# Where the running maxima are put into rows, and which queues bring the experts' weights, in an attention and mixture-of-experts kernel

**Trace summary.** How to read it: one execution, slowest core, us unless ns; L and a number is a source line. 1 busy time by engine, 2 the same in 40 slices (tenths; PEclk the granted TensorE clock), 3 DMA queues, 4 the chain that set the end, 5 groups by cost and what they waited for, 6 DMA issues and landing times.

```text
span 157.6 us, 3585 instructions; the slowest of 8 cores (155.0 to 157.6 us)
## 1 busy us (share of the span) xinstructions
PE 147.8 (94%) x1155; PEld 106.8 (68%) x1155; DVE 114.4 (73%) x417; ACT 97.9 (62%) x224; POOL 63.9 (41%) x115
## 2 busy tenths in 40 slices
PE   7998996699999999999999999999999997999992
PEld 2366886595655556566665576557767996999992
DVE  6798979849969889999589869923223378975572
ACT  6847764449876665567666667687865756422320
POOL 7796211299963548530023114325126367200000
PEclk9999999779999999999999999999999999999999
DMA  3675998121200003100000000000000000010001
GB/s 90 149 291 184 239 324 284 61 73 62 69 21 2 8 27 86 33 8 4 10 0 0 8 7 0 0 12 0 2 4 0 2 4 0 0 37 0 0 2 33
DMA packets 5260, 8.42 MB, mean 53 GB/s; under 512 B 618, under 2 KB 4458, under 8 KB 4858
## 3 DMA queue, kind: packets, MB, share of 16 engines
q1 hardware_dynamic: 5098, 7.87, 16.1%
q10 hardware_dynamic: 144, 0.33, 0.8%
HBM read 4.99 MB, written 0.26 MB: 33 GB/s over the span
## 4 chain that ended last, share of the span: by engine, by line
PE 79%; POOL 5%; issue 5%; DVE 4%; DMA 3%; ACT 3%; DVEq 0%; POOLq 0%
PE ps L1381 14%; PE ps L1257 14%; PE ps L1299 13%; PE ps L1319 11%; PE ps L1403 9%; PE ps L1282 3%; DMA xs<-x 3%; PE ps L1209 3%; POOL rs L620 2%; PE ps L1283 2%; PE ps L1143 1%; PE ps L1220 1%; ACT qop L1000 1%; PE ps L1329 1%; PE ps L1180 1%
## 5 line engine op out<-in xcount | busy, mean ns | idle before, releaser
L1078 ACT ACTIVATE probs<-ps 128x512 f32<-128x512 f32 (+1 forms) x80 | 41.5, 555 | 13.1 <-PE ps L1299 12.4
L819 DVE CUSTOM_DVE_ANT_0 unread<-ps,hidden_s 128x512 bf16<-128x512 f32 (+1 forms) x64 | 36.5, 619 | 6.6 <-PE ps L1257 6.3
L1257 PE MATMUL ps<-kop,qop 128*128 128x512 f32 (+1 forms) x96 | 33.6, 400 | 1.8 <-ACT qop L1000 1.4
L1299 PE MATMUL ps<-qop,kop 128*128 128x512 f32 (+1 forms) x80 | 29.8, 403 | 0.3 <-ACT probs L1078 0.2
L675 POOL TENSOR_SCALAR_AFFINE_SELECT probs<-probs 64x256 f32<-64x256 f32 x32 | 12.9, 411 | 36.9 <-ACT probs L1078 36.4
L1257 PEld LDWEIGHTS ps<-kop,qop 128*128 128x128 f32 x96 | 17.2, 192 | 8.9 <-DVE rowmax L819 4.1
L819 DVE CUSTOM_DVE_ANT_0 unread<-ps,hidden_s,first_max 128x256 bf16<-128x256 f32 (+1 forms) x32 | 18.8, 613 | 4.1 <-PE ps L1257 3.8
L1319 PE MATMUL ps<-probs,vop 128*9 128x256 f32 (+3 forms) x384 | 20.1, 327 | 0.0
L1381 PE MATMUL ps<-h_head,w_head 128*128 128x256 f32 x64 | 19.6, 306 | 0.2 <-DVE shared L937 0.2
L1299 PEld LDWEIGHTS ps<-qop,kop 128*128 128x128 f32 x80 | 14.3, 188 | 5.8 <-ACT probs L1078 3.2
L1381 PE MATMUL ps<-h_head,w_rest 128*128 128x256 f32 x64 | 18.0, 282 | 0.0
(11 more groups left out here) (136 smaller groups left out, 246.9 us busy)
## 6 DMA issues: line engine op xcount, KB each, us to landing
w_s<-w SPq DMA_DIRECT2D x3, 1024.0 KB, 10.6
kop<-parts SPq DMA_DIRECT2D x12, 128.0 KB, 2.6
hidden_s<-later_params SPq DMA_DIRECT2D x1, 964.5 KB, 6.9
xs<-x SPq DMA_DIRECT2D x4, 128.0 KB, 4.3
kop<-probs SPq DMA_DIRECT2D x1, 512.0 KB, 7.7
mix_s<-mix_params ACTq DMA_DIRECT2D x1, 323.5 KB, 4.3
qop<-maxrows SPq DMA_DIRECT2D x8, 32.0 KB
yo<-shared SPq DMA_DIRECT2D x4, 64.0 KB, 2.3
```

Of the source, the lines that this page charges most:

```text
L819: v.tensor_tensor_reduce(out=unread[n % 2][:, 0:end - at], in0=max_b[n % MAX_BANKS][:, 0:end - at], in1=hidden[:, SEQ - W * (t + 1) + at:S ...
L1078: a.activation(probs_of(m)[:, i:i + n, at:at + w], exp_b[e % EXP_BANKS][:, 0:n * w].rearrange("p (i q) -> p i q", i=n), ACT.Exp, scale=SCALE)\
L1257: t_.matmul(max_b[n % MAX_BANKS][:, 0:end - at], queries_of(g, i, slice(t * P, (t + 1) * P)), keys_of(g, i, slice(at, end)), start=True, s ...
L1299: t_.matmul(to, kop[:, g, (j + s) * P:(j + s + 1) * P].bitcast(F32R), qop[:, g, i:i + n, h * HALF + first:(h + 1) * HALF].bitcast(F32R), s ...
```

**Starting point.**

| | before |
|---|---|
| time, median of 3 runs | 159.71 us |
| profiled execution, its own time | 159.34 us |
| its span, slowest core | 157.6 us |
| TensorE busy | 147.8 us (94%) |
| VectorE busy | 114.4 us (73%) |
| ScalarE busy | 97.9 us (62%) |
| GpSimd busy | 63.9 us (41%) |
| chain that ended last | TensorE 79%, GpSimd 5%, issue 5%, VectorE 4% |

**Reference program.**

```
x = x + mix(layernorm(x))              # (exp(-q^2/2)*exp(-k^2/2)) summed per head, times v, times Wo
h = layernorm(x) * s1 + t1
scores = einsum('bqhd,bkhd->bhqk', h@wq, h@wk); masked where key > query
x = x + (softmax(scores/sqrt(8)) @ (h@wv)) @ wo + bo
h = layernorm(x) * s2 + t2
weight = softmax over the top 2 of h@gate_w, zero for the other experts
x = x + sum_e weight_e * (silu(h@w1[e]) * (h@w2[e])) @ w3[e]
```

**Patch.** VectorE instead of ScalarE makes the rounded heads and the rests of the maxima, so TensorE needs two plain transposes for each context where it had two float32 matmuls and two of a rounded operand `relief`, which is gone with its identity `identr`. `w1` and `w2` are issued on ScalarE's queue after its unit `signs`, `w3` on SyncE's queue later, ahead of the late half's residual. The memsets of the blind rows go from GpSimd to VectorE. Many estimated durations and three constants of `work_order()` are new, which gives other orders. The diff, cut to its core (the other lines change estimates, such as `turn` from 0.3 to 0.22 and `q_spread` from 0.6 to 0.9, and the tables of units):

```diff
-FILL_FIRST, CHUNK_FIRST = 18.0, 1.0
-EASE = 0.1
+FILL_FIRST, CHUNK_FIRST = 18.0, 3.0
+EASE = 0.0
...
     pool("consts", 0, 2.9)
-    pool("blind", 0, 1.5)
-    pool("ones", 0, 1.1)
+    pool("ones", 0, 0.8)
     pool("zero_queries", 0, 1.75)
-    dve("zero_queries", 1, 4.0)
+    dve("zero_queries", 1, 3.2)
+    dve("blind", 0, 1.2)
...
+    unit("act", "w_loaded", 0, 1.2, 10.0, ("signs", 0))
     for n in range(EXPERTS):
-        act("w_heads", n, 0.55, ("x_loaded", NC - 1), *if_(n == 0, ("v_out", NC - 1)))
+        act("w_heads", n, 0.55, ("w_loaded", 0), *if_(n == 0, ("v_out", NC - 1)))
     for n in range(2 * EXPERTS):
         pool("w_rests", n, 0.68, ("w_heads", n // 4 * 2 + n % 2), *if_(n == 0, ("x1_normal", NC - 1)))
...
+        if h == 1:
+            sp("down_loaded", 0, 0.45, 5.0, ("residual_moved", 0), ("max_placed", NG - 1))
         sp("residual_moved", h, 1.8, 2.3, ("residual", 3 * h + 2), ("max_placed", NG - 1))
...
-        act("max_spread", c, 0.35, ("maximum", LAST_MAX[c]), *if_(c >= 2, ("turn_max", c - 2)))
-        pe("turn_max", c, 0.4, ("max_spread", c), *if_(c == 0, ("q_place", NC - 1)))
-        act("max_rows", c, 0.35, ("turn_max", c), *if_(c >= 2, ("max_placed", c - 2)))
+        dve("max_spread", c, 0.25, ("maximum", LAST_MAX[c]), *if_(c >= 2, ("turn_max", c - 2)))
+        pe("turn_max", c, 0.17, ("max_spread", c), *if_(c == 0, ("q_place", NC - 1)))
+        act("max_rows", c, 0.28, ("turn_max", c), *if_(c >= 2, ("max_placed", c - 2)))
         sp("max_placed", c, 0.45, 2.2, ("max_rows", c))
...
-                        sp.wait_ge(sem("mix_params_loaded"), 16)
-                        sp.wait_ge(sem("later_params_loaded"), 16)
-                        for n, w in enumerate((w1, w2)):
-                            sp.dma_start(w_s[n][:, :, :], w).then_inc(w_in[n], 16)
-                        sp.dma_start(w3_s[:, :, :, :], w3).then_inc(sem("down_loaded"), 16)
+                def down_loaded(_):
+                    sp.dma_start(w3_s[:, :, :, :], w3).then_inc(sem("down_loaded"), 16)
...
-                def blind(_):
-                    g_.memset(blind_queries, MASKED).then_inc(sem("blind_made"), 1)
-                    g_.memset(blind_keys, 0.0).then_inc(sem("blind_made"), 1)
-
...
-                    g_.tensor_copy(identr[:, :].bitcast(F32R), ident[:, :])
                     for e in range(EXPERTS):
...
-                for some in spread + relief:
+                for some in spread:
                     v.memset(some[:, :, :], 0.0).then_inc(sem("spread_cleared"), 1)
...
+                def blind(_):
+                    v.memset(blind_queries, MASKED).then_inc(sem("blind_made"), 1)
+                    v.memset(blind_keys, 0.0).then_inc(sem("blind_made"), 1)
...
+                def max_spread(c):
+
+                    g, h = CONTEXTS[c]
+                    parted = sem("max_parted")
+                    dve.wait_ge(sem("maximum"), LAST_MAX[c] + 1)
+                    if c >= 2:
+                        dve.wait_ge(sem("turn_max"), c - 1)
+                    else:
+                        dve.wait_ge(sem("spread_cleared"), c + 1)
+                    places = spread[c % 2][:, :, :].rearrange("p t (i x) -> p t i x", i=HG)
+                    head, rest = places[:, :, :, 0], places[:, :, :, SHARE]
+                    own_max = rowmax[:, g, :, tiles_of(h)].rearrange("p i t -> p t i")
+                    v.tensor_copy(head.bitcast(F32R), own_max).then_inc(parted, 1)
+                    dve.wait_ge(parted, c + 1)
+                    v.tensor_tensor(rest, own_max, head, ALU.subtract).then_inc(sem("max_spread"), 1)
...
+                def w_loaded(_):
+
+                    act.wait_ge(sem("later_params_loaded"), 16)
+                    for n, w in enumerate((w1, w2)):
+                        a.dma_start(w_s[n][:, :, :], w).then_inc(w_in[n], 16)
...
-                def max_spread(c):
-                    g, h = CONTEXTS[c]
-                    act.wait_ge(sem("maximum"), LAST_MAX[c] + 1)
-                    if c >= 2:
-                        act.wait_ge(sem("turn_max"), c - 1)
-                    else:
-                        act.wait_ge(sem("spread_cleared"), c + 3)
-
-                    def places(b):
-                        return b[c % 2][:, :, :].rearrange("p t (i x) -> p t i x", i=HG)
-                    own_max = rowmax[:, g, :, tiles_of(h)].rearrange("p i t -> p t i").unsqueeze(3)
-                    a.copy(places(spread)[:, :, :, 0:SHARE + 1:SHARE], own_max.to_broadcast([P, TH, HG, 2]))
-                    a.mul(places(relief)[:, :, :, SHARE:SHARE + 1].bitcast(F32R), own_max, -1.0).then_inc(sem("max_spread"), 1)
...
                 def turn_max(c):
                     pe.wait_ge(sem("max_spread"), c + 1)
-                    if c == 0:
-                        pe.wait_ge(sem("ones"), 1)
                     misc_free(("turn_max", c))
                     for t in range(TH):
-                        to = misc[0:MAX_ROWS, t * P:(t + 1) * P]
-                        t_.matmul(to, spread[c % 2][:, t, 0:MAX_ROWS], ident[:, :], start=t == 0, stop=False)
-                        last = t_.matmul(to, relief[c % 2][:, t, 0:MAX_ROWS].bitcast(F32R), identr[:, :].bitcast(F32R),
-                                         start=False, stop=t == TH - 1)
+                        last = t_.transpose(misc[0:MAX_ROWS, t * P:(t + 1) * P], spread[c % 2][:, t, 0:MAX_ROWS], ident[:, :])
                     last.then_inc(sem("turn_max"), 1)
```

More of the change, by code:

```diff
@@ L163, in work_order @@
         pool("x_bias", c, 0.67, ("x_normal", c))
-        pe("turn", c, 0.3, ("x_normal", c), *if_(c, ("turned", c - 1)))
+        pe("turn", c, 0.22, ("x_normal", c), *if_(c, ("turned", c - 1)))
         act("turned", c, 0.3, ("turn", c), *if_(c >= 2, ("values", c - 2), ("forms", c - 2)))
@@ L180, in work_order @@
         dve("x1_normal", c, 0.52, ("x1_root", c), *if_(c >= 2, ("turn1", c - 2)))
-        pe("turn1", c, 0.3, ("x1_normal", c), *if_(c, ("turned1", c - 1)))
+        pe("turn1", c, 0.22, ("x1_normal", c), *if_(c, ("turned1", c - 1)))
         act("turned1", c, 0.46, ("turn1", c), *if_(c >= 2, ("v", c - 2)))
-        pe("k", c, 0.68, ("turned1", c), *if_(c, ("k_rests", c - 1)))
+        pe("k", c, 0.7, ("turned1", c), *if_(c, ("k_rests", c - 1)))
         pe("v", c, 0.45, ("turned1", c), ("k", c), ("v_out", c - 1) if c else ("values_out", NC - 1))
-        pe("q_spread", c, 0.6, ("k_rests", c), ("signs", 0), *if_(c, ("q_place", c - 1)), *if_(0 < c <= 2, ("q_place_v", c - 1)))
+        pe("q_spread", c, 0.9, ("k_rests", c), ("signs", 0), *if_(c, ("q_place", c - 1)), *if_(0 < c <= 2, ("q_place_v", c - 1)))
         if c == 0:
             act("signs", c, 1.2, ("values_out", 0))
-        act("q_place", c, 0.5 * PLACED_BY_ACT[c], ("q_spread", c), ("zero_queries", 0), ("zero_queries", 1))
+        act("q_place", c, 0.62 * PLACED_BY_ACT[c], ("q_spread", c), ("zero_queries", 0), ("zero_queries", 1))
         if PLACED_BY_ACT[c] < HG:
-            dve("q_place_v", c, 0.6 * (HG - PLACED_BY_ACT[c]), ("q_spread", c), ("zero_queries", 0), ("zero_queries", 1))
+            dve("q_place_v", c, 0.68 * (HG - PLACED_BY_ACT[c]), ("q_spread", c), ("zero_queries", 0), ("zero_queries", 1))
         act("k_heads", c, 0.4, ("k", c))
@@ L203, in work_order @@
         for s in range(3):
-            pool("residual", 3 * h + s, 1.2, ("x1_deviation", h))
+            pool("residual", 3 * h + s, 1.11, ("x1_deviation", h))
+        if h == 1:
+            sp("down_loaded", 0, 0.45, 5.0, ("residual_moved", 0), ("max_placed", NG - 1))
         sp("residual_moved", h, 1.8, 2.3, ("residual", 3 * h + 2), ("max_placed", NG - 1))
@@ L224, in work_order @@
     for n, (m, s) in enumerate(MASKS):
-        pool("unseen", n, 0.8, ("exponential", LAST_OF_TILE[m, s]))
+        pool("unseen", n, 0.4, ("exponential", LAST_OF_TILE[m, s]))
     for m, (c, j) in enumerate(PAIRS):
         widths = tile_of(c, j)[1], tile_of(c, j + 1)[1]
-        pe("context", m, 0.3 + HG * sum(w / 2250 for w in widths), ("exponential", LAST_EXP[m]),
+        pe("context", m, 0.1 + HG * sum(w / 2250 for w in widths), ("exponential", LAST_EXP[m]),
            *if_(m == 0, ("k_rests", NC - 1), ("v_out", NC - 1), ("ones", 0)),
@@ L233, in work_order @@
         act("context_out", c, 0.27, ("context", LAST_PAIR[c]), *if_(c >= 2, ("turn_context", c - 2)))
-        pe("turn_context", c, 0.25, ("context_out", c))
+        pe("turn_context", c, 0.15, ("context_out", c))
         dve("reciprocals", c, 0.12, ("turn_context", c))
@@ L237, in work_order @@
     for h in range(2):
-        pe("turn_att", h, 0.25, ("attended", NG * h + NG - 1), *if_(h == 1, ("exponential", len(EXPS) - 1)))
+        pe("turn_att", h, 0.15, ("attended", NG * h + NG - 1), *if_(h == 1, ("exponential", len(EXPS) - 1)))
         act("att_turned", h, 0.27, ("turn_att", h))
-        pe("project", h, 0.5, ("att_turned", h))
+        pe("project", h, 0.4, ("att_turned", h))
```

(22 more changed lines are left out.)

**After the run.** Change in run time: +3.3%.

The changed kernel took 164.39 us (median of 4 runs, 164.35 to 164.46); the kernel before took 159.28 us beside it. The ratio is 1.033, with a 95% interval from 1.027 to 1.039: 3.3% slower, where 155.8 us was forecast. The profiled execution took 164.46 us, its slowest core (core 2) a span of 162.7 us; the other cores span 158.4 to 161.7 us.

What follows compares the result with a forecast made beforehand. TensorE was taken to bound the kernel from about 50 us to the end, with VectorE close behind. The sum was 159.7 - 5.7 + 1.8 = 155.8 us, expected between 152.8 and 158.8 us.

Steps and rivals of the forecast that it cites:

- Two plain transposes hold TensorE 0.22 us instead of 0.93 us, 5.7 us over eight contexts: Turning the maxima: TensorE held 0.71 us less for each context, 5.7 us over eight, six of them where TensorE has no gaps.
- VectorE's two instructions cost 0.4 us a context; 1.5 to 2 us of the gain go back for that: VectorE pays 3.2 us in all, about 2 where nearly full; scores wait more for banks, taking back 1.5 to 2 us.
- The memsets at the start: 1 us lost and as much won: At the start, GpSimd loses memsets of 1.47 and 1.09 us to VectorE; about 1 us lost and as much won.
- The new orders are worth from minus 1.5 to plus 1.5 us, at zero: New instruction orders: anything from minus 1.5 to plus 1.5 us, put at zero.
- The moved weights: no more than 0.5 us: Early traffic loses 1 MB of weight transfers, but the first score waits for query placement: no more than 0.5 us.
- The strongest way to the other side: VectorE's extra 3.2 us and memsets precede awaited maxima; early chain grows 3 us, TensorE's gain becomes waiting: 161.5 us.
- A time slower by over 2%: Whole kernel: the outcome of being slower by over 2%, given a chance of 0.06.

**Why the prediction was wrong.**

The forecast was 155.8 us, and the changed kernel took 164.39, against 159.28 before.

**The main cause: VectorE's new short instructions stood behind GpSimd's.** There are sixteen of them, a cast and a subtraction for each of eight contexts. Each makes 8 elements a partition out of SBUF into SBUF and takes 0.17 us when alone. Five of the sixteen were issued while GpSimd worked on tensors in SBUF, and took 0.83 to 3.10 us, each ending with GpSimd's instruction or run. TensorE waited 1.24 and 2.68 us for the turns behind them, between 53 and 61 us, and its granted clock was 0.51 for the next 3 us. With the last seven of the sixteen subtractions that GpSimd makes for the weights' rests put behind the maxima, and nothing else changed, the kernel took 157.74 us instead of 164.39; with all sixteen left out, 157.57 us. On the slowest core, 5.7 us of that lie in the stretch from the first to the last matmul of the second scores, those for the exponentials (66.5 us instead of 72.2). That alone is more than the whole loss of 5.1 us, and without the collisions in that stretch the change makes the kernel 1.0% faster instead of 3.3% slower. The Trainium skill, page "SBUF — State Buffer", section "Who interferes with whom", says that VectorE and GpSimd share one pair of ports, that a VectorE copy or cast in its two-port modes contends with GpSimd, that one with two inputs in SBUF contends with a GpSimd instruction that reads SBUF, and that "the other fully blocks". This case's trace agrees for both of the new instructions, the cast (3.10 us) and the subtraction (1.07 us).

**Step by step.**

- *Two plain transposes hold TensorE 0.22 us instead of 0.93 us, 5.7 us over eight contexts.* Right in mechanism and nearly in size: a turn took 0.26 us, and the stretch of the exponentials was 66.5 us without collisions, against 71.4 us with the same orders and the old turns: 4.9 us. Seven of the eight turns lie in that stretch, and not six.
- *VectorE's two instructions cost 0.4 us a context; 1.5 to 2 us of the gain go back for that.* This is the step that failed. Their lone length was right (0.17 us each), but they were priced from a row in which GpSimd didn't stand in the way. Against the 66.5 us without collisions, the changed kernel's 72.2 us are 5.7 us more. The kernel before could have warned: its trace has an instruction of the same kind, from SBUF to SBUF on 2 elements a partition, that takes 0.17 us elsewhere, and 0.99 us beside the second of GpSimd's memsets, which ran from 8.93 to 10.02 us:

```profile
9.06 0.99 DVE L737 TENSOR_SCALAR ve<-st 128x2 f32<-128x2 f32 x1
```

- *An earlier pair of them*, of 1.11 and 0.96 us at 39.5 and 40.7 us, held TensorE for 1.59 us. What that cost the kernel isn't shown. The kernel with the seven subtractions moved has the same pair and the same wait, and the four cores of the changed kernel that reached the exponentials first, at 47.7 us, had waited 0.45 us behind it; with the work back on ScalarE, the first cores to get there did so at 48.0 us.
- *The memsets at the start: 1 us lost and as much won.* The loss was about as put, the win didn't come. They ran ahead of the first statistics, which began at 6.71 instead of 4.94 us. On the core that was least delayed they put the first of these matmuls back by 1.0 us (47.7 instead of 46.7) with the maxima on VectorE, and by 1.2 us (48.0 instead of 46.8) with them on ScalarE. In the kernel's time, which is that of the slowest core, they show with 2.0 us in the first case (162.38 us with the memsets alone put back on GpSimd) and not at all in the second (161.72 us with them on VectorE, 161.74 us on GpSimd). In the first, TensorE worked at half clock from 11 to 13 us on the slowest core, as it did not on six of the eight.
- *The new orders are worth from minus 1.5 to plus 1.5 us, at zero.* Wrong in size: with everything of the change undone but the orders, the kernel took 161.72 us, 2.4 us over the kernel before. Of its span's 2.0 us, 1.5 lie ahead of the exponentials (49.2 us instead of 47.7) and 0.7 behind them (39.0 instead of 38.3), while the stretch between is 0.2 us shorter. Which of the two changed constants or of the estimates does it was not tried.
- *The moved weights: no more than 0.5 us.* Right: 161.74 and 161.72 us with them on either queue.
- *The strongest way to the other side* named early growth of 3 us by orders and memsets and the gain becoming waiting, 161.5 us. The direction was that of the result, and on the least delayed core 2.6 us did appear ahead of the exponentials (47.7 instead of 45.1); but what ate the gain was collisions with GpSimd and not a full VectorE. A time slower by over 2% had been given 0.06.

The spans of one execution each, from the kernel before to the changed one by single steps:

| kernel | slowest core, us | fastest core, us |
|---|---|---|
| before | 157.6 | 155.0 |
| new orders | 159.6 | 157.3 |
| weights' queues too | 160.0 | 157.1 |
| memsets on VectorE too | 160.6 | 158.3 |
| maxima's heads and rests on VectorE too, GpSimd's last seven subtractions behind them | 155.8 | 152.8 |
| those seven where the orders had put them: the changed kernel | 162.7 | 158.4 |

By the fastest core the orders cost 2.3 us and the memsets 1.2, the short turns give 5.5, and the collisions take 5.6. The slowest core has 6.9 us for the collisions. Of these, 1.2 lie ahead of the exponentials (51.8 us instead of 50.6), where the two kernels run the same lists: the slowest core of the changed one had a mean clock of 0.83 from 10 to 20 us, and every core of the other had 1.00 there. By what chance or cause it fell isn't shown. Another order of steps would share the time out a little differently.

**What to carry to other kernels.**

Before a short instruction that reads and writes SBUF is moved to VectorE, read from the timeline what GpSimd does at that moment: its price can be, instead of its own 0.17 us, the rest of GpSimd's run (3.10 us here), and an order made from estimated durations doesn't know that. Where GpSimd's run has slack, it is made to wait for the short instruction; here the kernel took 6.7 us less with that alone. And when a change also renews the estimates that all lists are made from, the orders are a change of their own, to be measured apart. Where the cores of one execution differ by more than the effect looked for (here 47.7 to 51.8 us ahead of the exponentials, in one kernel), kernels are compared on the least delayed core as well as on the slowest.

**What the runs showed of the hardware.**

- A blocked VectorE instruction didn't always get in between GpSimd's: the cast issued at 57.57 us, in the first of five back-to-back subtractions of some 0.7 us, ended behind the fifth. The two of 39.52 and 40.66 us ended with the one GpSimd instruction in which they were issued, though another followed at once. What makes the difference isn't shown. The page "SBUF — State Buffer" of the Trainium skill speaks in its section "Who interferes with whom" of the pair being held "for the whole instruction"; this trace agrees at 39.52 and 40.66 us, while at 57.57 us it was the whole run, 3.10 us.
- VectorE's maxima, which read PSUM and SBUF, kept their 0.69 us beside GpSimd's subtractions: those from 48 to 51 us ran during the run that began at 47.07 us. The five instructions that were held had all their tensors in SBUF.

```profile
47.07 3.51 POOL L634 TENSOR_TENSOR w_rest<-w_s,w_head 128x256 fp32r<-128x256 f32 x5 [0.26 <-ACT w_head L1066]
...
49.40 0.69 DVE L815 CUSTOM_DVE_ANT_0 unread<-ps,hidden_s 128x512 bf16<-128x512 f32 x1
```

- A gap of TensorE can be paid twice: after waits of 1.24 and 2.68 us its clock was at half for 3 us, in which the weight loads of line 1261 took 0.33 to 0.34 us instead of 0.19. With the waits gone, the same stretch was at 1.00. It isn't so after every gap: behind the same wait of 1.59 us at 42 us, the mean clock from 42 to 52 us was 0.83 on core 2 and 1.00 on core 4.
